# A transformer layer with routed experts: a lead of twelve units for the row maxima, and second choices' rows added on two engines

### What does this kernel compute?

```python
q, k, v = split(x @ w_qkv)                    # (b, 16, 512, 8) each
attn = softmax(q @ k.T / sqrt(8))
x = layernorm(x + (attn @ v) @ w_out)
scores, experts = top_k(softmax(x @ Wr), 2)   # scores divided by their sum
y_fb = gelu(x @ fw1 + fb1) @ fw2 + fb2        # for tokens over an expert's capacity
for e in range(8):
    # the first 320 eligible tokens idx that chose e
    y[idx] += (gelu(x[idx] @ W1[e] + b1[e]) @ W2[e] + b2[e]) * w_e[idx]
    # tokens over the capacity take y_fb and no later expert
x = layernorm(x + y)
```

### What was edited?

LEAD goes from 11 to 12, and with it DRAIN from 5 to 4. The side tasks from `max1` on stand one unit earlier. In the last batch the doubled first norms stand in the last two units instead of the last three.

In the tail GpSimd adds the second choices' rows to the first's for odd chunks only, and it does so for the next pair's odd chunk before the root of the current pair. For even chunks VectorE adds both loads to z itself, the second choices' first. ScalarE normalises two tiles of each chunk instead of three, and GpSimd two instead of one.

```diff
-LEAD = 11
+LEAD = 12
 DRAIN = H - LEAD
...
-    AT = {"norm1": 2, "outT": 3, "max1": 5, "proj": 7, "q": 8, "k": 10, "norm0": 11, "max0": 13, "v": 15}
+    AT = {"norm1": 2, "outT": 3, "max1": 4, "proj": 6, "q": 7, "k": 9, "norm0": 10, "max0": 12, "v": 14}
...
                 if b == BATCH - 1 and u >= DRAIN:
                     first_norm(u - DRAIN)
-                    if u >= UNITS - 3:
+                    if u >= UNITS - (DRAIN - 2):
                         first_norm(u - 2)
...
-NORM_TILES = ST - 1
+NORM_TILES = ST // 2
...
-        for k in range(*ROOTS[0]):
-            add_second(k)
+        add_second(1)
         for j, (first, end) in enumerate(ROOTS):
             if j + 1 < len(ROOTS):
-                add_second(ROOTS[j + 1][0])
+                add_second(ROOTS[j + 1][0] + 1)
             root(j, slice(first * ST, end * ST))
-            if j + 1 < len(ROOTS):
-                add_second(ROOTS[j + 1][0] + 1)
             if j > 0:
                 for k in range(*ROOTS[j - 1]):
                     normalise(k, j - 1)
...
         def add_choices(k):
 
             zb = z[:, tiles_of(k), 0:E]
-            dve.wait_ge(second_added, k + 1)
+            if k % 2 == 1:
+                dve.wait_ge(second_added, k // 2 + 1)
+            else:
+                dve.wait_ge(sum_load[k % RING_LOADS], 32 * (k // RING_LOADS + 1))
+                step(vec.tensor_tensor(zb, zb, loaded(k, 1), ALU.add))
             vec.tensor_tensor(zb, zb, loaded(k, 0), ALU.add).then_inc(sums_added, 1)
```

### What did one profiled run look like?

The page is one execution under the profiler, slowest core; times in us unless marked ns, Lnnn a source line. Parts: engine busy times, 40 slices in busy tenths (PEclk is TensorE's granted clock), DMA queues, the critical chain, the costliest instruction groups (busy, mean ns, idle before and its releaser), DMA issues. The chain is left out here.

```text
span 1002.4 us, 18661 instructions
## 1 busy us (share of the span) xinstructions
PE 953.5 (95%) x6840; PEld 361.0 (36%) x6840; DVE 859.1 (86%) x1899; ACT 711.6 (71%) x1402; POOL 262.1 (26%) x272
## 2 busy tenths in 40 slices
PE   3999999999999999999999999999999899999991
PEld 1122322323232332222322323232322356777670
DVE  5989898989999999989898989999998679647456
ACT  2078787878778787888787878778778773353574
POOL 4002223130303031312223130303011000265487
PEclk8599999999999999999999999999999999999996
DMA  5655463626353536354364636353410053111565
GB/s 167 186 104 150 107 175 98 165 79 164 117 118 118 117 118 138 119 115 148 86 171 110 151 87 162 117 118 117 108 34 24 15 189 136 60 48 38 166 201 147
DMA packets 102220, 119.98 MB, mean 120 GB/s; under 512 B 11440, under 2 KB 82480, under 8 KB 102128
## 3 DMA queue, kind: packets, MB, share of 16 engines
q1 hardware_dynamic: 98144, 110.50, 40.0%
q0 software_dynamic: 2480, 6.64, 2.9%
q10 hardware_dynamic: 1504, 1.64, 0.5%
HBM read 61.86 MB, written 56.10 MB: 118 GB/s over the span
## 5 line engine op out<-in xcount | busy, mean ns | idle before, releaser
L728 DVE TENSOR_REDUCE neg_max<-max_ps 128x1 f32<-128x512 f32 x1024 | 650.4, 679 | 58.8 <-PE max_ps L470 52.2
L612 ACT ACTIVATE probs<-ring_ps 128x512 f32<-128x512 f32 x1008 | 532.8, 601 | 141.3 <-PE ring_ps L488 141.0
L470 PE MATMUL max_ps<-k_main,q_main 64*128 64x512 bf16 x1024 | 378.4, 393 | 13.2 <-DMA q_main<-qk_rows 10.7
L488 PE MATMUL ring_ps<-q_tail,k_tail 64*128 64x512 bf16 x1008 | 315.5, 379 | 0.1
L478 PE MATMUL ring_ps<-q_main,k_main 64*128 64x512 bf16 x1008 | 307.1, 382 | 0.5
L499 PE MATMUL pv_ps<-probs,v_ones 128*32 128x512 f32 x2048 | 272.7, 605 | 1.2 <-ACT probs L612 0.8
L478 PEld LDWEIGHTS ring_ps<-q_main,k_main 64*128 64x128 bf16 x1008 | 69.8, 94 | 262.9 <-ACT probs L612 215.3
L470 PEld LDWEIGHTS max_ps<-k_main,q_main 64*128 64x128 bf16 x1024 | 94.5, 94 | 139.2 <-DVE neg_max L728 85.8
L488 PEld LDWEIGHTS ring_ps<-q_tail,k_tail 64*128 64x128 bf16 x1008 | 94.0, 94 | 16.5 <-DMA q_tail<-max_part 0.4
L378 POOL TENSOR_TENSOR z_stage<-z,attn_out 128x512 f32<-128x512 f32 x15 | 20.1, 1338 | 302.5 <-issue 279.6
L499 PEld LDWEIGHTS pv_ps<-probs,v_ones 128*32 128x32 f32 x2048 | 40.3, 108 | 80.0 <-ACT probs L612 50.5
(11 more groups left out here) (209 smaller groups left out, 853.0 us busy)
## 6 DMA issues: line engine op xcount, KB each, us to landing
qk_rows<-part SPq DMA_DIRECT2D x93, 384.0 KB, 3.1
q_main<-qk_rows SPq DMA_DIRECT2D x62, 256.0 KB
k_main<-qk_rows SPq DMA_DIRECT2D x62, 256.0 KB
sum_rows<-zero_row SPq DMA_DIRECT2D x16, 512.0 KB, 3.3
x_rows<-z SPq DMA_DIRECT2D x16, 272.0 KB, 3.4
z<-in_L_attn_x SPq DMA_DIRECT2D x16, 256.0 KB, 8.4
x1T_sooner<-sum_rows SPq DMA_DIRECT2D x16, 256.0 KB, 3.0
x1T_rest<-sum_rows SPq DMA_DIRECT2D x16, 256.0 KB, 3.1
```

Of the source, the lines that this page charges most:

```text
L470: nc.tensor.matmul(max_ps[:, n % BANKS, :], q_main[c][rows, pair, t * P:(t + 1) * P], k_main[c][rows, pair, :], start=True, stop=True).the ...
L488: nc.tensor.matmul(exp_bank(b, n), k_tail[c][rows_of(j % 2), 2 * g + j // 2, t * P:(t + 1) * P], q_tail[c][rows_of(j % 2), 2 * g + j // 2, ...
L612: nc.scalar.activation(probs[u % 2][:, j, :], exp_bank(b, n), ACT.Exp, scale=SCALE).then_inc(exp_done, 1)
L728: nc.vector.tensor_reduce(neg_max[pair // HP][:, parity_of(slot), pair % HP, t:t + 1], max_ps[:, n % BANKS, :], AX.X, ALU.max, negate=True ...
```

### How fast was the old version?

| | before |
|---|---|
| median of 3 runs | 1004.98 us (1004.0 to 1005.09) |
| the profiled execution's own time | 1004.25 us |
| its span in the profile | 1002.4 us |
| TensorE busy | 953.5 us (95%) |
| VectorE busy | 859.1 us (86%) |
| ScalarE busy | 711.6 us (71%) |
| GpSimd busy | 262.1 us (26%) |

### Did it help?

Faster: a run takes 1.5% less time than it did.

| | before | after |
|---|---|---|
| median | 1004.65 us (1004.0 to 1005.09, 4 runs) | 989.32 us (989.13 to 989.87, 4 runs) |
| span of the profiled execution | 1002.4 us | 987.5 us |
| first and last exponential | 49.0 and 789.7 us | 51.4 and 785.3 us |
| first and seventh root of the tail | 945.16 and 988.88 us | 940.59 and 974.44 us |

The ratio is 0.9848, 95% interval 0.9835 to 0.9861: faster by 1.5%, outside the range that was forecast. Of the 14.9 us between the two spans, 4.4 us are there when the last exponential starts, 4.4 us at the end of the last scatter, and the other 10.5 us come in the tail.

A forecast was written before the change was run, and what follows sets the result against it. Attention was taken to run at VectorE's and TensorE's pace, the tail at a GpSimd-VectorE loop, then at GpSimd's 6.4 us a pair. Tail -3.7 and attention +2.1 gave -1.6 us: 1003.4 us, range 1000.2 to 1006.2 us.

The forecast's parts named there:

- 3.7 us for the tail: Tail: the last root comes 3 to 5 us earlier, less some for slower GpSimd operations; counted as -3.7 us.
- what the twelfth lead unit costs: Attention: one steady-state unit becomes one of maxima only and one of exponentials only; 2.71 + 2.29 - 2.93 = +2.1 us.
- the moved side tasks: Attention: moving them ends no wait that the author could see, so they give nothing.
- the unit of maxima: Attention: the added unit of maxima only takes 4 x 0.677 = 2.71 us, with VectorE busy nearly throughout.
- a unit of exponentials: Attention, after the last maximum: a unit of exponentials only takes 2.29 us, against 2.93 us in steady state.
- the loop of root, add, VectorE's add, statistics and aggregate: Tail: this chain of waits takes 7.5 us a pair late on; with the odd chunk's add ahead, the add leaves it.
- GpSimd becomes the tighter engine: Tail: root 2.10, one add 1.25 and four normalisations 3.0 make 6.4 us a pair on GpSimd.
- four normalisations at 0.75 us = 3.0 us: Tail: GpSimd's four normalised tiles a pair, priced at 0.75 us each, within its 6.4 us a pair.
- 3.2 us were to be given back: Tail's end: GpSimd normalises six tiles after the 4-tile root where three overlapped VectorE's work, and four before it instead of two.
- the six ahead of the last two roots: Tail's end: six tiles that GpSimd normalises after the 4-tile root, put at 4.5 us.
- The strongest way to the other side: Tail: GpSimd's fifteen more tiles run at 0.93 us, nearly all its gain is lost, 1006.6 us; slower had chance 0.18.

### Why was the prediction wrong?

The forecast was 1003.4 us (1000.2 to 1006.2), the kernel took 989.3 us. The direction was right, the size was not. The main cause of the outcome is the order on GpSimd in the tail: its add for the next pair of chunks now stands ahead of the root of the variance instead of behind it, which is worth about 10 of the 15 us. I had counted 3.7 us for the tail. The rest is a wait in attention that I had not seen.

**Attention: +2.1 us was forecast, it became 4.4 us earlier.** The prediction reckoned what the twelfth lead unit costs, one unit of maxima only and one of exponentials only against one in steady state, and said of the moved side tasks that they end no wait. The sum of the cost was right: two kernels in which the wait described next was practically gone, one with a lead of eleven and one with twelve, start their last exponential at 782.7 and 784.8 us. Its parts were not, and their errors cancel, which is luck: the unit of maxima was put at 2.71 us, but the first exponential comes 2.3 us later (51.2 against 48.9 us); a unit of exponentials in place of one in steady state was to save 0.64 us, but the time from the first exponential to the last is only 0.2 us shorter (733.6 against 733.8 us).

The step that failed is a term that the prediction put at nothing without a reason: what the longer lead does to the waits of the steady state. What it said of the moved side tasks held. The main cause of attention's gain is a wait once a batch: maximum 63 of a batch and maximum 0 of the next took the same one of the three PSUM banks (the memory that TensorE writes to), since the numbering started anew, and TensorE, which takes its work in order, waited until VectorE had read the newest maximum. Before, the two matmuls are 1.79 us apart; with only the lead lengthened 1.34 us, because VectorE then starts on maximum 63 0.60 us after TensorE's matmul instead of 1.05 us (means over the middle batches). The change of batch falls one unit earlier there, right behind a unit in which TensorE also transposes outputs (four matmuls, 0.66 us); that this is why VectorE has caught up is inferred and was not tried by itself. 0.45 us at each of the fifteen changes of batch come to the 6.8 to 7.1 us by which the exponentials take less. With the lead left at eleven and only the banks numbered on over the batches, the distance is 1.32 us and the kernel 0.9926 of before (0.9909 to 0.9942); the lead gave 0.9949 (0.9931 to 0.9967). The moved side tasks do nothing: the lead of twelve with all tasks in their old units took 999.35 us, with the tasks moved 999.54 us.

The profile of before had the sign of it. I took the steady state as a mean, 2.93 us a unit, and left unasked which units are slower than their neighbours. By the distance between the first exponentials of successive units, averaged over the middle batches, unit 4 without a side task took 2.79 us before, and unit 9 or 12, as empty, 2.50 us. With only the banks numbered on over the batches unit 4 took 2.50 us, and unit 5 2.74 us instead of 2.91 us.

**Tail: -3.7 us was forecast, it became about -10 us.** The kernel with only the attention changed has a span 10.1 us longer than after. The mechanism was right: in the loop of root, add, VectorE's add, statistics and aggregate, the add left the path. That this is the main cause, the largest of the whole outcome, two runs show: with only the order changed in the tail of before, both of GpSimd's adds ahead of the root, the seventh root came 34.0 us after the first instead of 43.7 us, and the kernel took 993.6 us; in the kernel after with only that add put behind the root again, the pair was 7.49 us again and the kernel took 999.0 us. The add costs more than its own 1.25 us there, since VectorE's add and statistics of that chunk wait for both it and the root. With the add ready beforehand, VectorE goes on while GpSimd computes the root, and root and add, 3.3 us a pair, both leave the path between the first root and the seventh. What sets the pair then is the busier of the two engines. Late it is VectorE, at 6.27 us, where the forecast had 6.6 us for it.

The step that failed is the next one, that GpSimd becomes the tighter engine at 6.4 us a pair. Its term "four normalisations at 0.75 us = 3.0 us" took the mean of all of them. The row of GpSimd's normalisations (L1137) in before shows what it mixes:

```profile
L1137 POOL TENSOR_SCALAR y_fb<-z,rstd,shift x15: 445/909/981, 956.3 to 995.5; 128x128 f32<-128x128 f32 x15
```

and in after:

```profile
L1137 POOL TENSOR_SCALAR y_fb<-z,rstd,shift x30: 437/443/993, 947.4 to 981.9; 128x128 f32<-128x128 f32 x30
```

A tile takes either about 0.44 us or 0.87 to 0.99 us. It is slow where VectorE adds two tensors in SBUF (the memory in which the engines keep their tiles), and fast where VectorE takes statistics. So four tiles are 1.73 us where VectorE is at its statistics, and 2.71 us where they start beside its adds. GpSimd's pair is 2.10 + 1.26 + 1.73 = 5.1 us or 2.10 + 1.26 + 2.71 = 6.1 us. The Trainium skill states in the page SBUF — State Buffer, section "Who interferes with whom", that a VectorE instruction with two SBUF inputs contends with a GpSimd instruction that reads SBUF, and that one with at most one SBUF input does not, unless it runs in a mode that uses both ports. The trace agrees: 0.44 us beside the statistics, 0.87 to 0.99 us beside the two-input adds. So a mean of both cases fits neither.

The 6.1 us lie within VectorE's 6.27 us: ahead of the late roots GpSimd waits 0.2 us. In the two pairs from the second root to the fourth GpSimd did become the tighter engine, but at 5.17 and 5.27 us instead of 6.4 us: its roots follow its adds after 0.1 us, and VectorE's last small instruction ahead of the root, 0.17 us otherwise, ends with GpSimd's add:

```profile
949.10 1.26 POOL L1127 TENSOR_TENSOR x1T_rest<-x1T_rest 128x512 f32<-128x512 f32 x1
...
949.63 0.76 DVE L1612 TENSOR_SCALAR moments<-moments 128x8 f32<-128x8 f32 x1
```

**The end: 3.2 us were to be given back, nothing was against before.** The forecast had the seventh root 6.9 us earlier and counted 3.7 us. Beside the kernel with only the attention changed, the seventh root is 9.6 us earlier and the span 10.1 us shorter, so of the 6.4 us by which the tail was mis-sized 2.7 us stand at the seventh root and 3.7 us behind it. The step that failed here is the price of GpSimd's tiles once more: the six ahead of the last two roots were put at 4.5 us by the same mean and took 2.59 us. They do stand on the path, as the forecast said: from the start of the seventh root to that of the last it was 9.29 us before, 7.91 us with only the order of the adds changed, and 8.80 us after. The new split of the normalisation and VectorE's half of the adds so cost about 0.9 us there.

**Rival.** The strongest way to the other side, a tail that gains almost nothing since GpSimd's tiles run at their slow 0.93 us each, did not come: 24 of the 30 tiles took about 0.44 us (the median of the row above is 443 ns), and the ten that stood on the path behind the seventh root, all of them fast, took 1.73 + 2.59 = 4.3 us together.

### What carries over to other kernels?

Where three buffers serve in turn and the count restarts with each batch, see whether the last of one batch and the first of the next fall on the same buffer; a unit that is slower than its equals in the folded timeline gives it away, a mean over the steady state hides it. In a loop over two engines, a short operation that does not need the loop's last result belongs ahead of the operation that waits for it: ahead of it, it runs in time in which the engine would have waited anyway, as long as its inputs are there and the engine is not the busier one; behind it, it keeps the other engine waiting for both. A duration that has two values should be priced by the one that will hold beside its new neighbours.

### What did the runs show of the hardware?

What I had not expected is how far apart the two durations of a GpSimd tile operation are, 0.44 us alone or beside VectorE's statistics against 0.87 to 0.99 us beside its adds of two tensors in SBUF, for the same 128x128 fp32 tile. Beside VectorE's adds of a result in PSUM, near the end, the tiles took 0.44 us too. VectorE is held up as well: in before one 128x512 add of VectorE, started right behind an add of GpSimd, took 1.67 us instead of 0.69 us:

```profile
948.41 1.25 POOL L1127 TENSOR_TENSOR x1T_sooner<-x1T_sooner 128x512 f32<-128x512 f32 x1
948.55 1.67 DVE L1589 TENSOR_TENSOR z<-z,x1T_rest 128x512 f32<-128x512 f32 x1 [2.88 <-POOL x1T_rest L1127]
```

GpSimd's add, which came first, kept its 1.25 us. It ended at 949.66 us, 1.11 us after VectorE's add had started, and VectorE ended 0.56 us later; that one engine held the other up for the whole instruction is inferred from these durations and was not tried by itself. It does not take an add on VectorE's side: the instruction on the 128x8 moments took 0.76 us beside GpSimd's add in after, 0.85 us with both adds ahead of the root, and 0.17 us with none beside it.
